# Macaron layer with FP4 feed-forwards on one core: the residual added by VectorE instead of by an identity product and ScalarE's copy

**Profiler page.** One profiled execution on the slowest core, in us unless ns is written; L12 is line 12 of the kernel. 1 busy time (PEld: TensorE's weight loads), 2 busy tenths in 40 slices (PEclk: granted clock), 3 DMA queues, 4 the chain that ended last, 5 costly groups with the idle time before them and its releaser, 6 DMA issues. The chain is left out here.

```text
span 291.2 us, 5659 instructions
## 1 busy us (share of the span) xinstructions
PE 243.4 (84%) x1487; PEld 188.2 (65%) x1487; DVE 218.3 (75%) x539; ACT 187.4 (64%) x427; POOL 226.8 (78%) x293
## 2 busy tenths in 40 slices
PE   0037798989998899999999995976799899989995
PEld 0024466676866769877877774753467668668784
DVE  1886999989889956445656556659999898888680
ACT  2446677787788565756666656375677877885562
POOL 5677799989989986646555597598989899898461
PEclk9999999999999999999999999899999999999999
DMA  6800000000000000000000000000001011011012
GB/s 157 233 0 0 2 1 2 0 1 0 0 0 2 1 0 2 0 2 2 2 1 0 0 0 0 3 0 0 0 3 38 0 36 36 0 38 36 3 40 68
DMA packets 7389, 5.19 MB, mean 18 GB/s; under 512 B 263, under 2 KB 6599, under 8 KB 7367
## 3 DMA queue, kind: packets, MB, share of 16 engines
q1 hardware_dynamic: 7366, 4.93, 6.1%
HBM read 2.83 MB, written 2.10 MB: 17 GB/s over the span
## 5 line engine op out<-in xcount | busy, mean ns | idle before, releaser
L1043 PE MATMUL b_g<-wguT,xqT 128*128 128x352 f32 x128 | 46.3, 484 | 10.4 <-ACT hqT L639 7.2
L1080 PE MATMUL b_d<-wdT,hqT 128*128 128x128 f32 (+1 forms) x384 | 54.0, 276 | 0.3 <-ACT hqT L639 0.2
L492 POOL TENSOR_TENSOR hq<-h_ngrid,h_nscale 128x352 f32<-128x352 f32 x64 | 50.9, 815 | 2.8 <-DVE h_ngrid L878 2.7
L481 POOL TENSOR_TENSOR h_v<-hid,h_inv 128x704 f32<-128x704 f32 x32 | 44.4, 1388 | 9.8 <-DVE h_inv L861 9.6
L1080 PEld LDWEIGHTS b_d<-wdT,hqT 128*128 128x128 f32 (+1 forms) x384 | 47.9, 191 | 1.2 <-ACT hqT L639 1.0
L1051 PE MATMUL b_u<-wguT,xqT 128*128 128x352 f32 x128 | 44.4, 470 | 2.1 <-DVE hid L839 2.1
L839 DVE TENSOR_TENSOR hid<-sg,b_u 128x704 f32<-128x704 f32 x32 | 27.8, 870 | 13.7 <-PE b_u L1051 13.6
L1043 PEld LDWEIGHTS b_g<-wguT,xqT 128*128 128x128 f32 x128 | 22.3, 193 | 22.8 <-ACT hqT L639 10.0
L937 DVE COPY probsT<-b_u 128x128 f32<-128x128 f32 (+3 forms) x32 | 15.6, 488 | 24.9 <-PE b_u L1127 24.9
L1051 PEld LDWEIGHTS b_u<-wguT,xqT 128*128 128x128 f32 x128 | 23.6, 194 | 15.3 <-DVE hid L839 4.3
L621 ACT ACTIVATE sg<-b_g 128x704 f32<-128x704 f32 x32 | 24.1, 755 | 14.1 <-PE b_g L1043 14.0
(11 more groups left out here) (102 smaller groups left out, 508.2 us busy)
## 6 DMA issues: line engine op xcount, KB each, us to landing
out<-resid SPq DMA_DIRECT2D x8, 256.0 KB, 2.3
resid<-L_attn_x SPq DMA_DIRECT2D x2, 256.0 KB, 4.6
w_gate_raw<-L_ffn_w_gate SPq DMA_DIRECT2D x1, 176.0 KB
w_up_raw<-L_ffn_w_up SPq DMA_DIRECT2D x1, 176.0 KB
w_down_raw<-L_ffn_w_down SPq DMA_DIRECT2D x1, 176.0 KB, 6.4
qkv_raw<-L_attn_W_q SPq DMA_DIRECT2D x1, 64.0 KB, 8.6
qkv_raw<-L_attn_W_k SPq DMA_DIRECT2D x1, 64.0 KB, 2.5
qkv_raw<-L_attn_W_v SPq DMA_DIRECT2D x1, 64.0 KB, 3.7
```

What stands on the lines that cost most here:

```text
L481: g.tensor_tensor(h_v4[:, j, :].rearrange("p (n k) -> p n k", k=BLOCK), hid[:, j, :, :].rearrange("p t (n k) -> p (t n) k", k=BLOCK), h_in ...
L492: g.tensor_tensor(hq[:, j, t, 0:F].rearrange("p (n k) -> p n k", k=BLOCK), h_ngrid[:, j, t * F:(t + 1) * F].rearrange("p (n k) -> p n k", ...
L1043: last = t_.matmul(b_g[:, t, 0:F], xqT[:, par, c * P:(c + 1) * P], wguT[:, 0, :], start=True, stop=True)
L1080: last = t_.matmul(at, hqT[0:r, t, c * P:(c + 1) * P], wdT[0:r, c, :], start=False, stop=(c == FC - 1))
```

**Starting point.**

- median of 3 runs: 292.03 us (291.69 to 292.13)
- profiled execution: 292.96 us, span 291.2 us, granted TensorE clock 0.992
- PE (matmul) busy: 243.4 us, 84%
- GpSimd busy: 226.8 us, 78%
- VectorE busy: 218.3 us, 75%
- ScalarE busy: 187.4 us, 64%
- identity products L1076, x128: 24.8 us
- copies of the bank L644, x16: 571 to 598 ns each

**Reference program.**

```python
def fp4_quant_dequant(x):                      # blocks of 16 along the last axis
    scale = max(max|x| of the block / 6.0, 1e-12)
    idx = jnp.searchsorted(_MID, jnp.abs(x / scale))
    return _GRID[idx] * jnp.sign(x) * scale    # grid 0, .5, 1, 1.5, 2, 3, 4, 6

def fp4_linear(x, w):
    return jnp.einsum('bsk,nk->bsn', fp4_quant_dequant(x), fp4_quant_dequant(w))

def _L0_ffn_ref(x, w_gate, w_up, w_down):
    h = jax.nn.silu(fp4_linear(x, w_gate)) * fp4_linear(x, w_up)
    return fp4_linear(h, w_down)

x = x + 0.5 * _L0_ffn_ref(_layernorm(x), w_gate, w_up, w_down)
x = x + _L0_attn_ref(_layernorm(x), W_q, W_k, W_v)     # causal, one head
x = x + 0.5 * _L0_ffn_ref(_layernorm(x), w_gate, w_up, w_down)
```

**Modification.** The identity product goes, and the first product of each down projection starts the accumulation. The copy of the bank on ScalarE goes, and VectorE adds the bank and the residual in one instruction. That instruction stands in VectorE's order after the hidden multiply of the step's first pair and before the search for its block maxima; on ScalarE the copy stood before the last `h_copy` of the step's middle part. Each step still signals `s_ffn` once.

```diff
@@ -638,11 +638,6 @@
                         act.wait_ge(s_down, 2 * n - 1 + t)
                     s.activation(hqT[:, t, :], b_g[:, t, 0:FC * P], ACT.Copy).then_inc(s_hqT, 1)
 
-            def ffn_finish(n, b):
-
-                act.wait_ge(s_down, 4 * n + 4)
-                s.activation(tiles(b), b_d[:, :].rearrange("p (t d) -> p t d", t=T), ACT.Copy).then_inc(s_ffn, 1)
-
             def ffn(base):
                 def step(b, k, new_rows=True, parts=(0, 1, 2)):
                     g = base + b
@@ -671,8 +666,6 @@
                             normalise(ffn_norm, g + 2, b + 2)
                         if seq(k):
                             h_scales(2 * g, 0, start and k == 0)
-                        if pair(2 * k - 3):
-                            ffn_finish(g - 2, b - 2)
                         if pair(2 * k - 2):
                             h_copy(2 * g - 2, start and k == 1)
                     if 2 in parts:
@@ -865,6 +858,12 @@
                 dve.wait_ge(s_xq, n)
                 v.tensor_tensor(x_ngrid[:, :], x_magic[:, :], x_sum[:, :], ALU.subtract).then_inc(s_xgrid, 1)
 
+            def ffn_finish(n, b):
+
+                dve.wait_ge(s_down, 4 * n + 4)
+                v.tensor_tensor(tiles(b), b_d[:, :].rearrange("p (t d) -> p t d", t=T), tiles(b),
+                                ALU.add).then_inc(s_ffn, 1)
+
             def h_add_magic(n, j):
                 dve.wait_ge(s_hsq, n + 1)
                 v.scalar_tensor_tensor(halves(h_sum, j), b_s[:, :, 0:F], ROUND_BASE, halves(h_v4, j),
@@ -908,6 +907,8 @@
                             mean_variance(ffn_norm)
                         if seq(k):
                             hidden(2 * g, 0)
+                        if pair(2 * k - 3):
+                            ffn_finish(g - 2, b - 2)
                     if 2 in parts:
                         if seq(k):
                             h_largest(2 * g, 0)
@@ -1064,7 +1065,7 @@
                         last = t_.transpose(b_g[:, t, c * P:(c + 1) * P], hq[:, j, t, c * P:(c + 1) * P], ident[:, :])
                     last.then_inc(s_hT, 1)
 
-            def down(n, j, g, b):
+            def down(n, j, g):
 
                 for t in range(2):
                     if j == 0 and t == 0 and isinstance(g, int) and g == 0:
@@ -1073,12 +1074,11 @@
                         pe.wait_ge(s_ffn, g)
                     i = 2 * j + t
                     at = b_d[:, i * P:(i + 1) * P]
-                    t_.matmul(at, ident[:, :], resid[:, bass.ds(b * T + i, 1), :], start=True, stop=False)
                     pe.wait_ge(s_hqT, 2 * n + t + 1)
                     for c in range(FC):
                         r = P if c < FC - 1 else FLAST
                         last = t_.matmul(at, hqT[0:r, t, c * P:(c + 1) * P], wdT[0:r, c, :],
-                                         start=False, stop=(c == FC - 1))
+                                         start=(c == 0), stop=(c == FC - 1))
                     last.then_inc(s_down, 1)
 
             def ffn(base):
@@ -1097,7 +1097,7 @@
                         if seq(k):
                             gate(2 * g + 1, 1, g, k % 2, "silu" if k < 2 else "copied")
                         if pair(2 * k - 3):
-                            down(2 * g - 3, 1, g - 2, b - 2)
+                            down(2 * g - 3, 1, g - 2)
                         if seq(k):
                             up(2 * g + 1, 1, k % 2, False)
                         if pair(2 * k - 2):
@@ -1106,7 +1106,7 @@
                         if seq(k + 1):
                             x_transpose(g + 1, (k + 1) % 2, start and k == -1)
                         if pair(2 * k - 2):
-                            down(2 * g - 2, 0, g - 1, b - 1)
+                            down(2 * g - 2, 0, g - 1)
                 return step
 
             def scores(n, i, par, b, first):
```

**Estimate beforehand.** The prediction took VectorE's wait for the bank to close a loop of 12.9 us a step against 11.4: ten periods at 1.5 us, 15 us, plus some 4 to 5 us for both feed-forwards' first waits; 311 us, range 303 to 318.

**Outcome.** Run time went up by 9.3%.

The changed kernel takes 319.73 us (317.82 to 322.87, four runs); beside it the kernel before took 291.97 us. The ratio is 1.093 (95% interval 1.087 to 1.099): slower by 27.8 us. The profiled execution is the slowest of the four, 322.87 us with a span of 321.1 us and over 1.5% above the fastest, so the ratio leaves it out, and sums taken from its trace come out some 3 us larger than those of the medians.

What follows compares the result with a forecast made beforehand.

Steps and rivals of the forecast that it cites:

- a wait in VectorE's order: Steady feed-forward steps: VectorE waits some 3 us for the bank, then adds for 0.68, before the maxima and x_ngrid.
- The price of a step at the full clock: Feed-forward loop from add through x_ngrid, xq, transposes and down products to the next add: 12.9 us a step against 11.4.
- the ten periods between new sequences: Twelve feed-forward steps start a new sequence; the ten periods between them cost 1.5 us each, 15 us.
- The removal of the identity products: TensorE's order in feed-forward steps: four identity products go, estimated at 0.2 us each, 0.8 us a step.
- The way to the other side: Feed-forwards: buffers absorb the wait, no loop closes, TensorE's 0.8 us comes through in ten to twelve steps; about 285 us.

**Why the time rose, and why by more than was forecast.**

**The main cause, forecast and shown: a wait in VectorE's order.** VectorE was told to add the bank and the residual right after the hidden multiply of the step. The bank is complete 2.0 us later in a step at the full clock and 3.1 to 3.6 us later in the longer steps (some 3 us forecast). VectorE takes its instructions in order, so the block maxima and x_ngrid wait with it. xq on GpSimd, the transposes of the next sequence and the next down products on TensorE hang on x_ngrid, and the next add hangs on those products. With the wait alone put into the kernel before, and nothing else changed, the kernel took 310.36 us against 291.68: 18.7 us, at 12.98 us a step against 11.4. With the add moved to the end of VectorE's step, where the bank is already complete, the whole change took 287.98 us. The Trainium skill states the ground of this in "PSUM — Partial Sum Buffer", "Engine vs sequencer instructions": ScalarE's, VectorE's and GpSimd's queues are strictly first in, first out. The trace of the changed kernel agrees: in one step the maxima, whose input was there at 77.46, began at 81.28, behind an add that began at 80.67.

**The price of a step at the full clock, forecast at 12.9 us, is right.** The changed kernel's one step with a granted clock of 1.00 took 12.90 us, the steps with TensorE's pause filled by useless products 12.8 to 13.2 us, and those with the wait alone 12.98. The add was forecast at 0.68 us from another VectorE instruction of the same shape and took 0.69. The forecast total, 311 us, is what the kernel takes when the clock holds (311.51 us with the pause filled). That is not luck: the ten periods between new sequences, forecast to cost 15 us more, cost 15.5 us more there (from the third transposes of a feed-forward to the eighth, 65.15 and 64.29 us against 57.16 and 56.82).

**The step that failed: TensorE was priced at its full clock throughout.** The forecast step of 12.9 us, with 0.8 us less for TensorE to do, leaves TensorE idle for some 2.3 us more than before, and the forecast charged the products behind that wait as in the kernel before, where the wait was 0.2 us. In the changed kernel's steady steps the pause before the transposes is 2.3 to 2.8 us, and behind seven of the ten pauses of this length the granted clock falls from 2.4 to 1.2 GHz: the twelve down products take 2.5 to 2.8 us where they take 1.50 at the full clock, and the gate products behind them up to 2.55 us and not 1.35. These products lie on the loop, so the step grows to between 14.1 and 15.6 us. With the pause filled by products that nobody reads, the clock stayed at 1.00 in the steady steps and the kernel took 311.51 us, 8.2 us less. This left-out term put the time, 319.73 us, above the top of the forecast range, 318. Of the whole loss of 27.8 us some 19 to 20 us are the wait and some 8 us the clock. It is no matter of one slow execution: the mean granted clock of the changed kernel was 0.952 to 0.967 in all four, with the pause filled 0.987 to 0.992.

The Trainium skill describes this in "TensorE: Matmul & The Clock Gate", "Part 1: The HAM clock gate": the clock goes to half or full rate by how busy TensorE has recently been. The trace agrees with it: the clock fell behind the pauses, and was back at 1.00 later in the same step, after the down and gate products had run.

The trace of the kernel before had shown the price once, in the attention. After a pause of 2.70 us TensorE's clock fell there too, to a mean of 0.51 from 180.74 to 183.98, and a pair of 128x256 products took 1.20 us where the same pair took 0.65 at 169.26:

```profile
169.26 0.65 PE L1118 MATMUL b_s<-anT,aqT 128*128 128x256 f32 x2
...
179.04 0.55 PE L1127 MATMUL b_u<-ident,probs 128*128 128x128 f32 x3 [2.70 <-ACT probs L715]
...
180.74 1.20 PE L1118 MATMUL b_s<-anT,aqT 128*128 128x256 f32 x2 [0.43 <-ACT probs L715]
```

**The removal of the identity products is worth 0.8 us a step on the loop, as forecast, and less by itself.** From the start of the transposes to the end of the next down products it took 9.36 us with the identity products in place (the kernel before with the wait alone) and 8.55 us without them (the changed kernel's step at the full clock). This 0.8 us pays for the add of 0.69 us, so the changed kernel's step of 12.90 us is no longer than the 12.98 of the wait alone. Taken out of the kernel before, with the residual left out, the same products brought 6.3 us in all and about 0.45 us a step. The likely reason, not tested, is that GpSimd's own work of 10.6 us a step stands right behind.

**The way to the other side** was named as a wait that does not close a loop, with about 285 us. In this order the loop does close. With the add at the end of the step it does not, and the kernel took 287.98 us: faster than before by 3.7 us, with steps of 10.9 us. The steady steps are as long as with the identity products merely taken out, which gave 285.40 us. The difference, 2.6 us, lies in the ends of the feed-forwards, as far as the traces show: there TensorE stood 1.14 us for an add in each of the two, and the second time its clock fell, so that twelve down products took 2.80 us and not 1.6.

**What to carry to other kernels.**

When work moves to another engine, price its place in that engine's order before its duration: look up when its last input is complete, and what stands behind it that others wait for. Here the change cost 27.8 us with its add in one place and gained 3.7 us with the same add in another. Where a forecast puts a new pause on TensorE, look in the trace of before for its longest pauses and the clock behind them, add a second case in which the products behind the new pause run at half the clock, and look whether they lie on the loop that was just made longer.

**What the runs showed of the hardware that was not expected.**

The granted clock did not follow TensorE's busy share of a step. In the kernel before, where the attention ends and the second feed-forward starts, TensorE was busy for only 9.07 of 13.00 us, and the clock stayed at 1.00; the longest pause there was 1.69 us:

```profile
186.00:199.00 13.00, 9.07 (x48) 5.90 (x47) 9.21 (x30) 8.36 (x21) 10.12 (x14) 1.00 0.00 1
```

With a pause of 1.77 us in each step (the wait alone) it stayed at 1.00 too, in steps in which TensorE was busy for 10.5 of 13.0 us. With pauses of 2.3 to 2.8 us it fell in most steps of the changed kernel, to a mean of 0.78 to 0.88. But the longest pause alone does not tell either. One pause of 2.34 us was followed by down products of 1.50 us, another of 2.32 us by 2.66; and with the add at the end of VectorE's step the clock fell once in a feed-forward, near the end of the kernel, behind several pauses of which the one right before was 1.14 us. What decides stays open. Useless products of 1.94 us in the pause made the kernel 8.2 us faster.
